# Field-pair products of a recommendation tower: two passes with looked-up couples, or three stages with gathered ones

## The edit

The batch goes in three stages of 256, 256 and 512 rows, each through all 124 duos; a short stage uses the first 256 columns of each buffer, and batches of four quads. All couples are gathered: a short couple takes 4 indirect DMAs, a long one 8, into a ring of 32 chunks of 128 rows (the same bytes as the 8 couples before). The one-hot comparisons, their matmuls and table loads, and the order of fields made for them are gone. The weights are read three times instead of twice. The MLP of the first half, after two stages, runs between duos of the third stage at the same duo numbers.

```diff
-PASSES = BATCH // COLS
-CHUNKS = COLS // P
+HALVES = BATCH // COLS
+STAGES = ((0, 256, (4, 4, 4, 4)), (256, 256, (4, 4, 4, 4)), (512, 512, (3, 3, 3, 3, 2, 2)))
+LAST = len(STAGES) - 1
+CHUNKS = BATCH // P
-BATCHES = (3, 3, 3, 3, 2, 2)
-ROWS_RING = 8
+ROWS_RING = 32
-LOOKED_UP = (0, 2, 4)
-
-COUPLE_AT = ((0, 0, 0, 1, 5, 9, 14, 20, 28, 36, 42, 54, 64, 74, 92, 100),
-             (-18, -12, -6, 0, 4, 9, 14, 20, 28, 36, 42, 54, 64, 74, 92, 106))
+COUPLE_AT = ((0, 0, 0, 1, 5, 9, 14, 20, 28, 36, 44, 52, 60, 76, 92, 100),
+             (-16, -8, -4, 0, 4, 9, 14, 20, 28, 36, 44, 52, 60, 76, 92, 100),
+             (-16, -8, -4, 0, 4, 9, 14, 20, 28, 36, 42, 54, 64, 74, 92, 106))
...
         def _(sp):
             sp.dma_start(idx[:], ids).then_inc(ids_loaded, 16)
-            ids_of_couple(0)
-            for n in range(2):
-                sp.wait_ge(small_loaded[n], 2 * 16)
-            for b in range(PASSES * W_BLOCKS):
+            for b in range(len(STAGES) * W_BLOCKS):
...
         def _(pool):
             pool.wait_ge(ids_loaded, 16)
-            for h in range(PASSES):
+            for s in range(len(STAGES)):
                 for j in range(COUPLES):
-                    if looked_up(h, j):
-                        continue
+                    first, chunks = first_chunk(s, j), STAGES[s][1] // P
+                    used = sum(first_chunk(t, k) < first + chunks - ROWS_RING
+                               for t in range(len(STAGES)) for k in range(COUPLES))
                     if used > 0:
                         pool.wait_ge(transposed, used)
-                    for c in range(CHUNKS):
+                    for c in range(first, first + chunks):
                         for f in range(2):
                             pool.indirect_dma_start(
-                                rows[:, j % ROWS_RING, c, f * EMBED:(f + 1) * EMBED], None, tables[2 * j + f],
+                                rows[:, c % ROWS_RING, f * EMBED:(f + 1) * EMBED], None, tables[2 * j + f],
...
         def _(dve):
-            dve.wait_ge(numbers_loaded, 16)
-            one_hots_of_couple(0)
-            one_hots_of_couple(1)
...
-                nc.vector.tensor_tensor(prod[:, to:to + 2, :], pbuf[:, at:at + 2, :], q, ALU.mult
+                nc.vector.tensor_tensor(prod[:, to:to + 2, 0:cols], buffer(number, cols), q, ALU.mult
                                         ).then_inc(drained, 1)
...
         def _(pe):
-            def look_up_couple(j):
...
-                for c in range(CHUNKS):
+                for c in range(chunks):
-                    done = nc.tensor.transpose(tps[:, c * P:(c + 1) * P], rows[:, j % ROWS_RING, c, :],
+                    done = nc.tensor.transpose(tps[:, c * P:(c + 1) * P], rows[:, (first + c) % ROWS_RING, :],
                                                ident[:])
...
-                    done = nc.tensor.matmul(pbuf[:, number % PS_BUFS * 2 + n, :], weights[a:a + EMBED, slot, at],
-                                            xs[a:a + EMBED, COUPLES * h + i // 2, :], start=True, stop=True)
+                    done = nc.tensor.matmul(to[:, n, :], weights[a:a + EMBED, slot, at],
+                                            xs[a:a + EMBED, i // 2, columns(s)], start=True, stop=True)
...
-                    done = nc.tensor.matmul(zacc[32 * g:32 * (g + 1), :], window[:, 30 - 2 * k:62 - 2 * k],
-                                            prod[:, number % RING * QUAD + g, :], start=(k == 0),
+                    done = nc.tensor.matmul(zacc[32 * g:32 * (g + 1), 0:cols],
+                                            window[:, 30 - 2 * k:62 - 2 * k],
+                                            prod[:, number % RING * QUAD + g, 0:cols], start=(k == 0),
                                             stop=(k == BLOCK - 1 or q == QUADS - 1))
```

More of the change, by code:

```diff
@@ L51, in all_duos @@
         if g % 2 == 0:
-            duos.append(((d, a, c), (a, c, b), ("special", first, second)))
-            left = (b, c, d)
-        else:
-            duos.append(((b, a, d), (c, b, d), ("special", first, second)))
-            duos.append((left, (a, c, d), ("cross", second - 2, second)))
+            duos.append(((c, b, d), (b, a, d), ("special", first, second)))
+            left = (a, c, d)
+        else:
+            duos.append(((a, c, b), (d, a, c), ("special", first, second)))
+            duos.append((left, (b, c, d), ("cross", second - 2, second)))
     return duos
@@ L78, in special_duo, with all_batches @@
     return next(d for d in range(DUOS) if DUOS_OF[d][2] == ("special", 2 * g, 2 * g + 1))
-def all_batches():
+def all_batches(s):
     found, first = [], 0
     while first < QUADS:
-        for size in BATCHES:
+        for size in STAGES[s][2]:
             if first < QUADS:
@@ L89, in all_batches, with batch_at @@
     return found
-def batch_at(d):
-    for batch in all_batches():
+def batch_at(s, d):
+    for batch in all_batches(s):
         if d == 2 * (batch[-1] + LAG) + 1:
@@ L97, in batch_at, with summed_at, couples_at, first_chunk @@
     return []
[L100 to L115, removed]
+def summed_at(s, d):
+    return batch_at(s - 1, d + DUOS) if s else [], batch_at(s, d)
+def couples_at(s, d):
+    return [(t, j) for t in range(len(STAGES)) for j in range(COUPLES)
+            if DUOS * t + COUPLE_AT[t][j] == DUOS * s + d]
+def first_chunk(s, j):
+    start, cols, _ = STAGES[s]
+    return (start * COUPLES + cols * j) // P
+def columns(s):
+    return slice(STAGES[s][0], STAGES[s][0] + STAGES[s][1])
+def half_columns(s):
+    first = STAGES[s][0] % COLS
+    return slice(first, first + STAGES[s][1])
+def half(s):
+    return STAGES[s][0] // COLS
+def build(nc, out, ids, tables, wtiles, wtop1, btop1, wtop2, btop2, wtop3, dense_rows, eye, ones):
     f32, i32, u32 = mybir.dt.float32, mybir.dt.int32, mybir.dt.uint32
@@ L128, in sem @@
             return ctx.enter_context(nc.semaphore(name))
-        rows = sb("rows", [P, ROWS_RING, CHUNKS, 2 * EMBED])
-        xs = sb("xs", [P, PASSES * COUPLES, COLS])
+        rows = sb("rows", [P, ROWS_RING, 2 * EMBED])
+        xs = sb("xs", [P, COUPLES, BATCH])
         special = sb("special", [P, SPECIAL_RING, 2, COLS])
@@ L159, in build @@
         ids_loaded = sem("ids_loaded")
[L160 to L161 removed]
         consts_loaded = sem("consts_loaded")
         mlp_loaded = sem("mlp_loaded")
[L164 to L165 removed]
+        gathered = [[sem(f"gathered{s}_{j}") for j in range(COUPLES)] for s in range(len(STAGES))]
         weights_loaded = [sem(f"weights_loaded{s}") for s in range(W_RING)]
@@ L177, in build, with buffer @@
         y_stored = sem("y_stored")
[L179 to L191, removed]
+        def buffer(number, cols):
+            at = number % PS_BUFS * 2
+            return pbuf[:, at:at + 2, 0:cols]
         block = ctx.enter_context(nc.Block())
@@ L227, in _ @@
                         sp.dma_start(to[:], of).then_inc(mlp_loaded, 16)
-            for h in range(PASSES):
+            for h in range(HALVES):
                 sp.wait_ge(relu_done, MLP_GROUPS * (h + 1))
@@ L253, in _ @@
         @block.scalar
         def _(act):
[L255 to L264, removed]
@@ L277, in copy_couple, with keep_block @@
                     act.wait_ge(drained, past * DUOS + special_duo(of) + 1)
[L278 to L281, removed]
-                elif g % 2 == 0:
[L283 to L288, removed]
+                lower, upper = tps[0:EMBED, 0:cols], tps[EMBED:P, 0:cols]
+                if j % 2 == 0:
+                    nc.scalar.activation(to[0:EMBED, 1, :], lower, ACT.Copy)
+                    b = slice(0, EMBED) if g % 2 == 0 else slice(EMBED, P)
+                    done = nc.scalar.activation(to[b, 0, :], upper, ACT.Copy)
+                elif g % 2 == 0:
                     nc.scalar.activation(to[EMBED:P, 0, :], upper, ACT.Copy)
                     done = nc.scalar.activation(to[EMBED:P, 1, :], upper, ACT.Copy)
+                else:
+                    nc.scalar.activation(to[0:EMBED, 0, :], lower, ACT.Copy)
+                    done = nc.scalar.activation(to[EMBED:P, 1, :], lower, ACT.Copy)
                 done.then_inc(special_ready, 1)
[L293 to L298, removed]
+            def keep_block(s, b):
+                cols = STAGES[s][1]
+                act.wait_ge(summed, QUADS * s + BLOCK * (b + 1))
+                if half(s):
+                    act.wait_ge(mlp_done, 4 * half(s))
+                nc.scalar.activation(zs[:, b, half_columns(s)], zacc[:, 0:cols], ACT.Copy
+                                     ).then_inc(act_kept, 1)
             def finish_group(h, n, bank):
@@ L308, in finish_group @@
                 done.then_inc(relu_done, 1)
-            for h in range(PASSES):
+            for s in range(len(STAGES)):
                 for d in range(DUOS):
[L312 to L317, removed]
+                    for t, j in couples_at(s, d):
+                        copy_couple(t, j)
+                    if s == LAST and d in MLP_AT:
```

(139 more changed lines are left out.)

76 lines of the change are left out of this document (26 added, 50 removed).

## The computation

```python
FIELDS, EMBED, BATCH = 32, 64, 1024
e = stack([tbl_f[ids[:, f]] for f in range(32)], axis=1)      # 1024 x 32 x 64
p, q = e[:, ids_x, :], e[:, ids_y, :]                         # the 496 pairs of fields
pw = einsum('bpi,pij->bpj', p, w)                             # w: 496 x 64 x 64
z = einsum('bpj,bpj->bp', pw, q)                              # 1024 x 496
h = concatenate([z, dense_ctx], axis=1)                       # 1024 x 512
h = maximum(h @ W_top1 + b_top1, 0.0)
h = maximum(h @ W_top2 + b_top2, 0.0)
y = h @ W_top3
```

## Baseline

| what | value |
|---|---|
| median of three runs | 458.92 us (458.1 to 459.52) |
| the profiled execution: time, span | 457.1 us, 455.3 us |
| granted TensorE clock, mean share of full | 0.996 |
| TensorE matmuls busy | 435.4 us (96%) |
| TensorE weight loads busy | 155.5 us (34%) |
| VectorE busy | 305.8 us (67%) |
| GpSimd (gathers) busy | 227.5 us (50%), last gather issued at 302.1 us |
| ScalarE busy | 68.5 us (15%) |
| read from HBM | 29.3 MB |
| TensorE's share of the chain that ended last | 96% |

### Its profile

One profiled execution on the slowest core, in us unless ns is written; L12 is line 12 of the kernel. 1 busy time (PEld: TensorE's weight loads), 2 busy tenths in 40 slices (PEclk: granted clock), 3 DMA queues, 4 the chain that ended last, 5 costly groups with the idle time before them and its releaser, 6 DMA issues.

```text
span 455.3 us, 5772 instructions
## 1 busy us (share of the span) xinstructions
PE 435.4 (96%) x2300; PEld 155.5 (34%) x2300; DVE 305.8 (67%) x298; ACT 68.5 (15%) x117; POOL 227.5 (50%) x236
## 2 busy tenths in 40 slices
PE   0859999999999999999999999999999999999997
PEld 0414333333333333333333333333333333333342
DVE  1766588777879687876876555785747778887500
ACT  0311311121110101113132201210121101010022
POOL 4887777777777777777777777740000000000000
PEclk9998999999999999999999999999999999999999
DMA  4681232733233223332332222221101101000000
GB/s 122 161 243 47 51 73 72 258 72 73 73 74 76 72 73 73 73 72 50 72 76 70 54 50 73 49 68 46 48 23 46 48 24 48 0 1 1 0 0 0
DMA packets 19466, 29.68 MB, mean 65 GB/s; under 512 B 5632, under 2 KB 5888, under 8 KB 19312
## 3 DMA queue, kind: packets, MB, share of 16 engines
q1 hardware_dynamic: 11092, 20.16, 15.1%
q0 software_dynamic: 7424, 7.62, 8.5%
q10 hardware_dynamic: 924, 1.54, 1.1%
HBM read 29.30 MB, written 0.00 MB: 64 GB/s over the span
## 4 chain that ended last, share of the span: by engine, by line
PE 96%; DMA 2%; issue 1%; ACT 0%; ACTq 0%; DVE 0%
PE pbuf L433 52%; PE zacc L450 25%; PE zacc L391 5%; PE tps L414 4%; PE tps L457 3%; PE pbuf L457 3%; DMA numbers<-numbers_d 2%; PE tps L463 2%; PE pbuf L463 2%; PE tps L469 1%; ACTq L257 0%; ACT h2s L305 0%; DVE prod L336 0%; ACT ys L307 0%
## 5 line engine op out<-in xcount | busy, mean ns | idle before, releaser
L355 DVE TENSOR_TENSOR prod<-pbuf,xs 128x1024 f32<-128x1024 f32 x232 | 267.3, 1217 | 93.0 <-PE pbuf L433 93.0
L248 POOL DMA_INDIRECT rows<-tbl_d,idx x232 | 227.3, 980 | 75.3 <-issue 69.8
L433 PE MATMUL pbuf<-xs,weights 64*128 64x512 f32 x992 | 239.5, 613 | 0.0
L433 PEld LDWEIGHTS pbuf<-xs,weights 64*128 64x128 f32 x992 | 87.5, 186 | 133.5 <-issue 77.4
L450 PE MATMUL zacc<-prod,window 128*32 128x512 f32 x992 | 116.0, 597 | 0.0
L450 PEld LDWEIGHTS zacc<-prod,window 128*32 128x32 f32 x992 | 27.5, 109 | 81.5 <-issue 59.4
L271 ACT ACTIVATE xs<-tps 128x512 f32<-128x512 f32 x29 | 17.4, 599 | 217.3 <-PE tps L414 217.3
L355 DVE TENSOR_TENSOR prod<-pbuf,special 128x1024 f32<-128x1024 f32 x16 | 19.5, 1218 | 16.2 <-PE pbuf L433 16.2
L414 PE MATMUL tps<-ident,rows 128*128 128x128 f32 x116 | 19.4, 291 | 5.6 <-issue 5.6
L414 PEld LDWEIGHTS tps<-ident,rows 128*128 128x128 f32 x116 | 12.4, 143 | 29.4 <-issue 29.4
L391 PE MATMUL zacc<-prod,zs 125*64 125x512 f32 x32 | 8.8, 694 | 10.5 <-DVE prod L336 10.5
(11 more groups left out here) (29 smaller groups left out, 73.8 us busy)
## 6 DMA issues: line engine op xcount, KB each, us to landing
weights<-wtiles_d SPq DMA_DIRECT2D x62, 256.0 KB, 2.7
rows<-tbl_d,idx POOLq DMA_INDIRECT x232, 2.5
h1s<-small_ids_d SPq DMA_DIRECT2D x6, 256.0 KB
zs<-tbl_d ACTq DMA_DIRECT2D x6, 250.0 KB
wt<-wtop_d SPq DMA_DIRECT2D x1, 1024.0 KB
dense<-dense_d SPq DMA_DIRECT2D x1, 512.0 KB
wt<-wtop_d SPq DMA_DIRECT2D x1, 512.0 KB
idx<-ids_d SPq DMA_DIRECT2D x1, 128.0 KB, 4.4
```

Of the source, the lines that this page charges most:

```text
L248: pool.indirect_dma_start(rows[:, j % ROWS_RING, c, f * EMBED:(f + 1) * EMBED], None, tables[2 * j + f], bass.IndirectOffsetOnAxis(ap=idx[ ...
L355: nc.vector.tensor_tensor(prod[:, to:to + 2, :], pbuf[:, at:at + 2, :], q, ALU.mult).then_inc(drained, 1)
L433: done = nc.tensor.matmul(pbuf[:, number % PS_BUFS * 2 + n, :], weights[a:a + EMBED, slot, at], xs[a:a + EMBED, COUPLES * h + i // 2, :], ...
```

## Expected

TensorE, never idle after the first 36 us, was taken as the bound: busy 435.4 - 23.0 + 11 + 2 = 425 us, plus 39 idle, a span of 464, plus 3.6 to the median: 468 us, 457 to 480 in 8 of 10 cases.

## Measured

Slower: a run takes 3.2% more time than it did.

The changed kernel takes 471.81 us (median of four runs, 470.87 to 473.78) against 458.51 us of the kernel before beside it: ratio 1.032, 95% interval 1.027 to 1.037. The profiled execution has a span of 469.4 us against 455.3, so 14.1 us are to be found.

A forecast was written before the change was run, and what follows sets the result against it.

The forecast's parts named there:

- The look-ups, -23.0 us: On TensorE: the look-ups are removed, 8.8 + 14.2 = 23.0 us.
- The short duo: Short stages: 0.76 us a duo instead of half of 1.43, over 248 duos +11 us.
- The forecast cycle of 6.1 us: Short stages: a batch of eight short duos and four quads should take about 6.1 us.
- The price before, 1.43 us: Kernel before, on TensorE: a product duo and half a summed quad are worth 1.43 us.
- The transposes, +2 us: On TensorE: three couples more to transpose, about 2 us added.
- Idle time at the start, 35 us: TensorE follows the gathers until couple 7, at about 50 us, and is idle for 35 us by then.
- the first gather: Start of the kernel: the first gather is issued at 5.4 us.
- the pace: Gathers at the start: 0.98 us and 0.30 us of issue each, so a short couple of four takes 5.1 us.
- the work: TensorE at the start: some 15 us of work done by couple 7, at about 50 us.
- The end: End of the kernel: 4 us idle on TensorE.
- The 3.6 us from span to measured median: Whole kernel: 3.6 us between span and measured median, taking 464 us to 468 us.
- The way to faster: Short duos cost exactly half of long ones, early gathers run without delay: 454 us; chance of faster 0.20.

## Afterwards

### Why the prediction was right, and which of its terms were off

The change made the kernel 3.2% slower, 458.5 to 471.8 us, where 468 us (457 to 480) had been forecast. It does two things. It gathers the three couples that were looked up, and TensorE, which the look-ups had kept busy, then waits for gathers: with this alone, in two long stages of 512 rows, the kernel took 473.9 us. And it cuts the first 512 rows into two stages of 256, which was to win the wait back. That it won only some 2 us is the main cause of the measured outcome: the same products are dearer in short stages, because VectorE holds TensorE up in them. Up to the start of the first half's MLP, where the whole difference of 14 us has arisen, the product matmuls keep TensorE for 154.1 us, against 129.9 in the kernel before and 133.4 in the one of two long gathered stages. With VectorE's multiply cut to half of the columns in the short stages and nothing taken from TensorE, the kernel ran in 449.8 us (one run), and those products took 131.4 us. The same cut in a kernel whose first stage is 512 rows gave a span only 5.8 us shorter instead of 21.4.

**The look-ups, -23.0 us.** Right; the matmuls of the kernel before that vanish are exactly these.

**The short duo.** The prediction took 0.76 us for a duo with half a quad, instead of half of 1.43, because VectorE's instruction has a fixed part and TensorE waits for it. The mechanism was right, the size was not: the trace has 0.80 us (eight duos and four quads in 6.38 us). Over 248 duos +11 us had been forecast, and products and sums together came to +24 us (+26.3 less 2.2 of overlap). VectorE's 0.61 us a duo was met (0.60 forecast). What was too small is the time that duos wait for it. The forecast cycle of 6.1 us left 1.0 us for waiting and for the two changes of group above the 12 x 0.427 us of pure work, and the trace needs 1.26 us. The price before, 1.43 us, was too high by a little as well: it added two rows that overlap, and the six duos and three quads took 8.49 us from start to start, 1.415 us each.

A burst of eight short duos takes 4.52 us; free of VectorE it took 3.68, so it waits 0.84 us, 0.11 us a duo. In the long stages a burst of six duos waits 5.78 - 5.35 = 0.43 us, 0.07 us a duo, and there are half as many. Two things make the short wait the larger, by an estimate from these traces. One is what does not halve with the columns: VectorE starts 0.75 us behind TensorE in a short burst (93.62 against 92.87) and 1.18 us in a long one, and two short multiplies cost it 2 x 0.609 - 1.147 = 0.07 us more than one long one. With the smaller batches a burst of six short duos took 3.32 us and so waits 0.54 us (3.32 less 6 x 0.427 and the 0.22 us of a change of group), not half of 0.43. The other is the longer burst: each duo more adds VectorE's 0.60 less TensorE's 0.43 us, and eight duos wait 0.84 us. Smaller batches in the short stages still brought the median only to 470.0 us, as each change of group costs too, so the batch size is not the main cause. More than three buffers were not tried.

On VectorE's price the Trainium skill has, in "VectorE: DVE Perf Modes", the section on the TRN2 errata, a formula for adding two fp32 tensors, (N + 151) / 0.96 ns. For N = 512 that is 691 ns, and for 1,024 it makes 1,224 ns, an estimate by that formula. The traces have 681 ns and 1,217 ns for these multiplies, so they agree to within 2%. The section also says that many small tiles pay the fixed part each time, and advises tiles of at least 512 elements; here the short duo has just 512, and the stage is still too short, because TensorE waits as well.

**The transposes, +2 us.** Too small: 12.9 to 19.0 us, some of it overlapping the products. Three couples more account for 2.0 us, as forecast. Most of the rest is that two short couples of two transposes cost more than a long one of four (2 x 0.44 us against 0.66), and some 1 us is that the first five short couples took 0.66 us each, at half of TensorE's later pace.

**Idle time at the start, 35 us.** Too large: 23.8 us. It was the time of couple 7, 50 us, less 15 us of work. The first error was the first gather, taken from the kernel before at 5.4 us; it was issued at 3.15 us, as the index load landed after 2.1 us instead of 4.4 with no tables and ids loaded beside it. The second was the pace, 1.25 us a gather instead of 1.28, without the stretched ones. Couple 3 was transposed at 24.5 us, not 29, and couple 7 at 45.7 us, not 50. The third and largest was the work: up to couple 7 TensorE was busy for 21.9 us, not 15, of which some 4.5 us (an estimate, worked out in the last section) is that it ran at half pace until about 34 us. The end left 3.0 us idle, not 4.

So TensorE's busy time was 18 us over the forecast (443 against 425) and its idle time 12 us under it (27 against 39). The sum missed the span by 5 us, as two errors went against each other. The 3.6 us from span to measured median were 2.4. That the time is nearer than its terms were is luck; the direction and the way in which short duos lose were not.

**The way to faster** needed short duos at half the price and gathers without delay, for 454 us. The gathers did run without delay; the price was the obstacle, as the 449.8 us with half of the multiply show from the other side. The short stages do shorten the wait: with all couples gathered and two long stages TensorE waited 48.6 us and the kernel took 473.9 us. They take 24.8 us off that wait and lose 20.7 us in the products and 3.0 us in the transposes, so their gain was 2.1 us of measured time.

### What to carry to other kernels

Before a loop is cut into shorter pieces, look at whether the engine behind the bounding one keeps up with it: here VectorE needed 1.15 us a duo beside TensorE's 0.85 within a burst, and in the short stages 0.61 beside 0.43. A busy time near 100% can hold such waits, and the spacing of the weight loads shows them. And multiply a small price per piece by all the pieces: a little under 0.1 us a duo over 248 duos took back nearly all that was won by halving the wait at the start (48.6 to 23.8 us).

### What the runs showed of the hardware that was not expected

**TensorE ran at half pace while the profile's clock row read 1.00.** A window of the changed kernel (length, busy time and instructions of each engine, then granted clock, DMA share, GB/s), with products and transposes in it and shortly behind it:

```profile
20.00:30.00 10.00, 5.83 (x24) 3.35 (x23) 3.46 (x5) 2.04 (x6) 7.56 (x9) 1.00 0.18 43
...
25.11 3.79 PE L360 MATMUL pbuf<-xs,weights 64*128 64x256 f32 x16
30.03 0.66 PE L340 MATMUL tps<-ident,rows 128*128 128x128 f32 x2 [1.13 <-issue]
...
34.61 0.41 PE L340 MATMUL tps<-ident,rows 128*128 128x128 f32 x2 [0.67 <-issue]
```

and the kernel with half of the multiply, in a window in which the clock row does fall:

```profile
35.00:38.20 3.20, 3.20 (x14) 1.94 (x13) 1.36 (x2) 1.03 (x3) 2.32 (x3) 0.50 0.11 25
...
34.82 0.66 PE L341 MATMUL tps<-ident,rows 128*128 128x128 f32 x2 [2.67 <-issue]
35.41 2.92 PE L361 MATMUL pbuf<-xs,weights 64*128 64x256 f32 x12
```

There 0.50 is the lower of the two levels, 1.2 of 2.4 GHz, behind 2.67 us without work, and the two transposes of a couple take 0.66 us. In the changed kernel they take 0.66 us up to 30.03 us too, and 0.41 us at 34.61; four duos from 25.11 us take 3.79 us, where four take 2.20 us later on. So up to about 34 us TensorE ran at the lower level, while it worked in pieces of 0.7 to 4.4 us with 1.1 to 4.5 us of idle time between them, and the clock of 1.00 for the whole span does not show it. The nine duos and five couples of that stretch kept TensorE some 4.5 us longer than at the later pace, by an estimate (8.3 against 5.1 us for the duos, 5 x 0.66 against 5 x 0.41 for the couples). It still waited 0.67 us at 34.61, so this time was taken from its waits for gathers.

In the kernel of two long gathered stages, where the first waits are 7 to 14 us, the row falls later on:

```profile
55.00:60.00 5.00, 5.00 (x17) 2.10 (x17) 2.50 (x3) 1.67 (x3) 3.78 (x5) 0.66 0.15 26
...
67.00:70.00 3.00, 3.00 (x20) 0.70 (x16) 0.88 (x1) 0.00 (x0) 2.31 (x3) 0.63 0.13 23
```

These are mixtures of the two levels. A sum of three quads that began at 66.55 us took 4.09 us instead of 2.78. TensorE still stood idle for 1.07 us before the transposes at 75.34 us and for 0.43 us before those at 84.66, so the gathers' pace hid most of it.

**VectorE's comparisons held up GpSimd's gathers.** From the timeline of the kernel before:

```profile
9.82 6.56 DVE L336 TENSOR_SCALAR prod<-h1s,numbers 125x512 f32<-125x512 int32 x16 [9.82 <-DMA numbers<-numbers_d]
...
13.63 2.86 POOL L248 DMA_INDIRECT rows<-tbl_d,idx  x1 [0.30 <-issue]
...
19.35 6.43 DVE L336 TENSOR_SCALAR xs<-h1s,numbers 125x512 f32<-125x512 int32 x16 [2.97 <-DMA h1s<-small_ids_d]
...
22.24 3.66 POOL L248 DMA_INDIRECT rows<-tbl_d,idx  x1 [0.30 <-issue]
```

The long gathers end at 16.49 and 25.90 us, 0.11 and 0.12 us after the comparisons (16.38 and 25.78), and a third, of 2.86 us, ends at 37.19 us, 0.12 us after the third group of comparisons. Outside these three stretches a gather takes 0.94 to 0.95 us (the first one 1.08), beside VectorE's multiplies too. Busy DMA engines do not do it: with the first stage's rows loaded plainly they were 90% busy from 11 to 19 us, and the gathers took 0.94 to 0.95 us. The nine stretched gathers cost GpSimd 8.3 us in all. So the look-ups, which filled TensorE's wait for gathers, also lengthened it. The match of the ends is what shows this; no run took the comparisons away alone.
